# Attention scores computed transposed, softmax normalised after the product with V

### What is the reference?

```python
H, HK, D, W, CAP = (16, 4, 128, 512, 20.0)
kwin = jnp.concatenate([kprev, k], axis=3)      # 1024 keys per block of 512 queries
vwin = jnp.concatenate([vprev, v], axis=3)
scores = jnp.einsum('bhnad,bhnkd->bhnak', q, kwin) / jnp.sqrt(jnp.float32(D))
scores = CAP * jnp.tanh(scores / CAP)
prev_ok = (j < W) & (j >= a)
cur_ok = (j >= W) & (j - W <= a)
mask = cur_ok[None] | prev_ok[None] & (blk > 0)
scores = jnp.where(mask[None, None], scores, -1e+30)
p = jax.nn.softmax(scores, axis=-1)
out = jnp.einsum('bhnak,bhnkd->bhnad', p, vwin)
```

### What was edited?

The scores are made transposed: 128 keys on the partitions, 512 queries along the row, in eight key tiles (`kt`) per round. exp writes straight into `a_pT`, the mask (stored transposed) is multiplied in there, and the tile is used as it lies by two matmuls: one with a column of ones, which accumulates the denominators in a 1x512 row, and one with V. At the end of a round the denominators are inverted, spread over the 128 partitions by a matmul with a row of ones (f32), copied to SBUF and multiplied into the output as it leaves PSUM. The score matmuls run two key tiles ahead, across the end of a round. Two PSUM banks hold scores and two hold outputs. The transposes, the row sums, the scaling of the probabilities and the copies of the transposed tiles are gone.

```diff
+                        t.matmul(ps_sT[kt % 2][:, :],
+                                 kFv[:, kvh, bq * 512 + kt * 128: bq * 512 + (kt + 1) * 128],
+                                 qFv[:, h, bq * 512: (bq + 1) * 512],
+                                 start=True, stop=True).then_inc(b.tE.h, 1)
...
+                    for kt in range(8):
+                        if kt < 6:
+                            emit_sT(hi, kt + 2)
+                        else:
+                            emit_sT(hi + 1, kt - 6)
...
+                            t.wait_ge(b.vE.h, v_h0 + kt + 1)
+                            t.matmul(ps_den[0:1, :], C["onesb"][:, :], pTv[:, kt, :],
+                                     start=(kt == 0), stop=(kt == 7)).then_inc(b.tE.h, 1)
...
+                            t.matmul(ps_o[op][:, :], vv[:, bq * 4 + kt, kvh * 128:(kvh + 1) * 128],
+                                     pTv[:, kt, :], start=(kt == 0),
+                                     stop=(kt == 7)).then_inc(b.tE.h, 1)
...
+                        t.wait_ge(b.vE.h, v_h0 + 9)
+                        t.matmul(ps_rb[:, :], C["onesf"][0:1, :], dsm[0:1, :],
+                                 start=True, stop=True).then_inc(b.tE.h, 1)
...
+                            s.wait_ge(b.tE.h, sT_rec[(hi, kt)])
+                            li = s.activation(tb[:, kt % 2, :], ps_sT[kt % 2][:, :],
+                                              AF.Tanh, scale=SQ_SCALE)
+                            li.then_inc(b.sE.h, 1)
+                            s.wait_ge(b.sE.h, s_h0 + 2 * kt + 1)
+                            s.activation(pTv[:, kt, :], tb[:, kt % 2, :], AF.Exp,
+                                         scale=CAP).then_inc(b.sE.h, 1)
...
+                            v.tensor_mul(pTv[:, kt, :], pTv[:, kt, :],
+                                         maskTv[:, bq, kt, :]).then_inc(b.vE.h, 1)
...
+                        v.wait_ge(b.tE.h, den_rec[(hi, 7)])
+                        v.reciprocal(dsm[0:1, :], ps_den[0:1, :]).then_inc(b.vE.h, 1)
...
+                        v.wait_ge(b.tE.h, rb_rec[hi])
+                        v.tensor_copy(rbb[:, :], ps_rb[:, :]).then_inc(b.vE.h, 1)
...
+                        v.tensor_mul(oFv[:, h, bq * 512:(bq + 1) * 512],
+                                     ps_o[op][:, :], rbb[:, :]).then_inc(b.vE.h, 1)
```

More of the change, by code:

```diff
@@ L43, in _host_consts @@
     sin = np.sin(ang).astype(np.float32)
-    masks = np.zeros((8, 128, 1024), dtype=BF)
+    masks = np.zeros((2, 8, 128, 512), dtype=BF)
     j = np.arange(1024)[None, :]
@@ L48, in _host_consts @@
         gblk = 2 * core + bq
[L49 to L54, removed]
+        alpha = np.arange(512)[:, None]
+        m = (j >= alpha) & (j <= alpha + WIN)
+        if gblk == 0:
+            m = m & (j >= WIN)
+        masks[bq] = np.ascontiguousarray(m.T).astype(BF).reshape(8, 128, 512)
     gsel = np.zeros((16, 128, 32), dtype=BF)
@@ L1301, in emit_attn @@
                 e3 = s3.enter_context
-                tb_t = e3(nc.sbuf_tensor("a_tb", [128, 2 * 1024], F32))
-                pb_t = e3(nc.sbuf_tensor("a_pb", [128, 2 * 1024], BF16))
+                tb_t = e3(nc.sbuf_tensor("a_tb", [128, 2 * 512], F32))
                 tb = tb_t[:, :].rearrange("p (k f) -> p k f", k=2)
-                pb = pb_t[:, :].rearrange("p (k f) -> p k f", k=2)
                 pT = e3(nc.sbuf_tensor("a_pT", [128, 8 * 512], BF16))
[L1307 to L1313, removed]
+                dsm = e3(nc.sbuf_tensor("a_dsm", [1, 512], F32))
+                rbb = e3(nc.sbuf_tensor("a_rbb", [128, 512], F32))
+                ps_sT = [e3(nc.psum_tensor(f"a_pst{k}", [128, 512], F32)) for k in range(2)]
+                ps_den = e3(nc.psum_tensor("a_psd", [128, 512], F32))
+                ps_rb = e3(nc.psum_tensor("a_psrb", [128, 512], F32))
+                ps_o = [e3(nc.psum_tensor(f"a_pso{k}", [128, 512], F32)) for k in range(2)]
+                sb_masks = e3(nc.sbuf_tensor("a_masks", [128, 2 * 8 * 512], BF16))
+                maskTv = sb_masks[:, :].rearrange("p (bq kt j) -> p bq kt j", bq=2, kt=8)
                 mks = b.ds("mask")
@@ L1320, in _ @@
                     b.wait_bar(sy, a3_bar)
-                    sy.dma_start(out=C["maskv"],
-                                 in_=d["masks"].rearrange("m p j -> p m j")).then_inc(mks.h, 16)
+                    sy.dma_start(out=maskTv,
+                                 in_=d["masks"].rearrange("bq m p j -> p bq m j")
+                                 ).then_inc(mks.h, 16)
                     mks.inc(16)
@@ L1327, in emit_attn @@
                 v_attn_in = b.vE.n
[L1328 to L1416, removed]
-                        @blk.tensor
[L1419 to L1424, removed]
-                        pT_pv_t[0] = b.tE.inc()
-                        t_o = pT_pv_t[0]
-                        @blk.vector
-                        def _(v, bq=bq, h=h, t_o=t_o):
-                            v.wait_ge(b.tE.h, t_o)
-                            v.tensor_copy(oFv[:, h, bq * 512:(bq + 1) * 512],
-                                          ps_o[:, :]).then_inc(b.vE.h, 1)
-                        o_free[0] = b.vE.inc()
@@ new lines, in emit_attn, with s_h0f, v_h0f, emit_sT @@
+                heads = [(bq, h) for bq in range(2) for h in range(NH)]
+                NHD = len(heads)
+                sT_rec = {}
+                pv_rec = {}
+                den_rec = {}
+                rb_rec = {}
+                def s_h0f(hi):
+                    return sA3 + 16 * hi
+                def v_h0f(hi):
+                    return vA3 + 11 * hi
+                def emit_sT(hi, kt):
+                    if hi >= NHD:
+                        return
+                    bq, h = heads[hi]
+                    kvh = h // 4
+                    @blk.tensor
+                    def _(t, bq=bq, h=h, kt=kt, kvh=kvh, hi=hi):
+                        if hi == 0 and kt == 0:
+                            t.wait_ge(b.vE.h, v_attn_in)
+                        if kt >= 2:
+                            t.wait_ge(b.sE.h, s_h0f(hi) + 2 * (kt - 2) + 1)
+                        elif hi > 0:
+                            t.wait_ge(b.sE.h, s_h0f(hi - 1) + 2 * (kt + 6) + 1)
+                        t.matmul(ps_sT[kt % 2][:, :],
+                                 kFv[:, kvh, bq * 512 + kt * 128: bq * 512 + (kt + 1) * 128],
+                                 qFv[:, h, bq * 512: (bq + 1) * 512],
+                                 start=True, stop=True).then_inc(b.tE.h, 1)
+                    sT_rec[(hi, kt)] = b.tE.inc()
@@ new lines, in emit_attn, with _ @@
+                sA3 = b.sE.n
+                vA3 = b.vE.n
+                emit_sT(0, 0)
+                emit_sT(0, 1)
+                for hi in range(NHD):
+                    bq, h = heads[hi]
+                    kvh = h // 4
+                    s_h0 = b.sE.n
+                    v_h0 = b.vE.n
+                    assert s_h0 == s_h0f(hi) and v_h0 == v_h0f(hi)
+                    for kt in range(8):
[3 more added lines that the diff above has]
+                            emit_sT(hi + 1, kt - 6)
+                        @blk.tensor
+                        def _(t, kt=kt, v_h0=v_h0):
+                            t.wait_ge(b.vE.h, v_h0 + kt + 1)
+                            t.matmul(ps_den[0:1, :], C["onesb"][:, :], pTv[:, kt, :],
+                                     start=(kt == 0), stop=(kt == 7)).then_inc(b.tE.h, 1)
+                        den_rec[(hi, kt)] = b.tE.inc()
+                        @blk.tensor
+                        def _(t, bq=bq, kt=kt, kvh=kvh, v_h0=v_h0, op=hi % 2):
+                            t.wait_ge(b.vE.h, v_h0 + kt + 1)
+                            t.matmul(ps_o[op][:, :], vv[:, bq * 4 + kt, kvh * 128:(kvh + 1) * 128],
+                                     pTv[:, kt, :], start=(kt == 0),
+                                     stop=(kt == 7)).then_inc(b.tE.h, 1)
+                        pv_rec[(hi, kt)] = b.tE.inc()
+                    @blk.tensor
+                    def _(t, v_h0=v_h0):
+                        t.wait_ge(b.vE.h, v_h0 + 9)
+                        t.matmul(ps_rb[:, :], C["onesf"][0:1, :], dsm[0:1, :],
+                                 start=True, stop=True).then_inc(b.tE.h, 1)
+                    rb_rec[hi] = b.tE.inc()
+                    @blk.scalar
+                    def _(s, hi=hi, s_h0=s_h0):
+                        for kt in range(8):
+                            s.wait_ge(b.tE.h, sT_rec[(hi, kt)])
[5 more added lines that the diff above has]
+                                         scale=CAP).then_inc(b.sE.h, 1)
+                    b.sE.inc(16)
+                    for kt in range(8):
+                        @blk.vector
+                        def _(v, bq=bq, kt=kt, hi=hi, s_h0=s_h0):
+                            v.wait_ge(b.sE.h, s_h0 + 2 * kt + 2)
+                            if hi == 0 and kt == 0:
+                                v.wait_ge(mask_dl[0], mask_dl[1])
```

(23 more changed lines are left out.)

### Where does the old version spend its time?

The page is one execution under the profiler, slowest core; times in us unless marked ns, Lnnn a source line. Parts: engine busy times, 40 slices in busy tenths (PEclk is TensorE's granted clock), DMA queues, the critical chain, the costliest instruction groups (busy, mean ns, idle before and its releaser), DMA issues.

```text
span 8495.4 us, 73611 instructions; the slowest of 8 cores (8429.2 to 8495.4 us)
## 1 busy us (share of the span) xinstructions
PE 6005.3 (71%) x25114; PEld 2473.8 (29%) x25114; DVE 2736.4 (32%) x4438; ACT 1564.0 (18%) x2461; POOL 883.4 (10%) x772
## 2 busy tenths in 40 slices
PE   5777777677499979997998156333333549997999
PEld 1222222212134434443444123111111224443444
DVE  4555555555411221122121332433333122122121
ACT  4444444444200000000000000022222000000000
POOL 2433434343200000000000000000000000000000
PEclk6555555555579989998999577555555769998999
DMA  4343343433234434433434214100000233333433
GB/s 146 123 149 130 138 143 125 149 120 148 99 109 139 139 129 155 162 134 124 156 142 142 99 50 125 34 0 0 0 0 1 89 108 129 149 148 124 154 148 140
DMA packets 257947, 955.92 MB, mean 113 GB/s; under 512 B 110001, under 2 KB 116274, under 8 KB 158258
## 3 DMA queue, kind: packets, MB, share of 16 engines
q1 hardware_dynamic: 247506, 877.81, 29.5%
q10 hardware_dynamic: 10080, 73.40, 2.3%
HBM read 814.84 MB, written 136.31 MB: 112 GB/s over the span
## 4 chain that ended last, share of the span: by engine, by line
PE 60%; DVE 17%; DMA 9%; issue 8%; ACT 4%; POOL 1%; SPq 0%; DVEq 0%; ACTq 0%; POOLq 0%
PE f_pg L684 13%; PE f_pu L684 13%; PE f_py L860 13%; DVE q_whb L464 5%; PE q_psS L365 4%; PE q_psTH L367 3%; DVE a_ls L1385 2%; PE a_py L1505 2%; ACT a_pb L1355 2%; PE a_pspT L1398 2%; DMA q_nat<-wgu 2%; DMA cache_gu<-q_whb 1%; PE a_pso L1422 1%; DMA a_wnat<-wo 1%; PE a_pss L1369 1%
## 5 line engine op out<-in xcount | busy, mean ns | idle before, releaser
L684 PE MATMUL f_pg<-f_xn,f_wgu 128*128 128x512 bf16 x5120 | 1164.4, 387 | 127.4 <-DVE f_xn L185 127.4
L684 PE MATMUL f_pu<-f_xn,f_wgu 128*128 128x512 bf16 x5120 | 1153.1, 384 | 0.0
L860 PE MATMUL f_py<-f_h,f_wp 128*128 128x512 bf16 x5120 | 1127.3, 383 | 26.6 <-DVE f_h L702 13.7
L489 POOL TENSOR_TENSOR q_tau<-q_mm,q_sig 128x512 bf16<-128x512 bf16 x768 | 883.2, 1150 | 1393.1 <-DVE q_mm L451 1314.5
L451 DVE TENSOR_TENSOR q_mm<-q_aT,q_psTH 128x512 bf16<-128x512 bf16 x768 | 528.8, 688 | 965.0 <-PE q_psTH L367 965.0
L699 DVE CAST f_u<-f_pu 128x512 bf16<-128x512 f32 x320 | 220.1, 688 | 1872.7 <-PE f_pu L684 1872.6
L365 PE MATMUL q_psS<-q_sg,sb_bsel 32*128 32x512 bf16 x768 | 447.1, 582 | 446.4 <-DVE q_whb L464 412.7
L684 PEld LDWEIGHTS f_pg<-f_xn,f_wgu 128*128 128x128 bf16 x5120 | 508.4, 99 | 763.4 <-issue 223.1
L860 PEld LDWEIGHTS f_py<-f_h,f_wp 128*128 128x128 bf16 x5120 | 503.4, 99 | 652.0 <-issue 64.3
L684 PEld LDWEIGHTS f_pu<-f_xn,f_wgu 128*128 128x128 bf16 x5120 | 506.2, 99 | 620.6 <-issue 71.7
L1398 PE MATMUL a_pspT<-sb_idn,a_pb 128*128 128x128 bf16 x1024 | 129.5, 306 | 755.6 <-DVE a_pb L1389 755.6
(11 more groups left out here) (122 smaller groups left out, 3681.0 us busy)
## 6 DMA issues: line engine op xcount, KB each, us to landing
f_wgu<-cache_gu SPq DMA_DIRECT2D x320, 1024.0 KB, 6.9
q_nat<-wgu SPq DMA_DIRECT2D x32, 4096.0 KB, 18.2
f_wp<-cache_wp SPq DMA_DIRECT2D x90, 1024.0 KB, 8.5
f_wp<-cache_wp ACTq DMA_DIRECT2D x70, 1024.0 KB, 8.3
cache_gu<-q_whb SPq DMA_DIRECT2D x64, 1024.0 KB, 6.7
q_nat<-wp SPq DMA_DIRECT2D x16, 4096.0 KB, 16.5
cache_wp<-q_whb SPq DMA_DIRECT2D x64, 512.0 KB, 4.6
a_xnsb<-xn SPq DMA_DIRECT2D x44, 512.0 KB, 4.3
```

Of the source, the lines that this page charges most:

```text
L489: g.tensor_mul(tauv[:, pp, :], mmv[:, pp, :], sigv[:, i, :]).then_inc(b.gE.h, 1)
L684: _li = t.matmul(ps[:, :], wguv[:, sl, gu, i, hs * 128:(hs + 1) * 128], xnv[:, i, :], start=(i == 0), stop=(i == NDC - 1))
L860: _li = t.matmul(ps_y[par][:, 0:TT], wpv[:, sl, j, :], hv[:, j, :], start=(j == 0), stop=(j == 63))
```

### How long did it take before?

| what | value |
|---|---|
| time, median of 2 runs | 8613.6 us (8520.48 to 8706.72) |
| time of the profiled execution | 8496.92 us |
| span of its slowest core (core 7) | 8495.4 us |
| TensorE busy, whole span | 6005.3 us, 71% |
| VectorE busy, whole span | 2736.4 us, 32% |
| ScalarE busy, whole span | 1564.0 us, 18% |
| attention core, 100 us from 5800: TensorE, VectorE, ScalarE busy | 32.02, 38.57, 27.41 us |
| granted TensorE clock there (1 is 2.4 GHz) | 0.53 |

### What happened to the run time?

The edit saved 7.3% of the run time.

| kernel | undisturbed runs | all runs |
|---|---|---|
| before | 8459 to 8520 us | median 8705.41 us (10 runs) |
| after | 7868 to 7877 us | median 8034.15 us (11 runs) |

The ratio of the undisturbed runs is 0.927, 95% interval 0.923 to 0.932: the kernel is faster by 7.3%.

A forecast was written before the change was run, and what follows sets the result against it. Latency, not an engine, was taken to bound the attention core; 32 rounds at 14.5 us (464 us) instead of 1129 give back about 665 us, so 8530 becomes 7865, raised to 7890 us for a slower reciprocal, range 7780 to 8040.

The forecast's parts named there:

- What bounds the stage before: Attention core: latency, no engine busy for half a slice; transposes wait 6.79 us for VectorE; 32 rounds of 35.3 us, 1129 us.
- The pace of a key tile: Attention core after: ScalarE 1.25 to 1.35 us, TensorE 1.28 us; about 1.3 us a tile, eight tiles 10.4 us.
- The end of a round: Serial denominator drain, reciprocal 0.7, broadcast 1.12, copy and multiply 0.69 each, mask 0.42; about 4 us not hidden.
- The broadcast: End of a round: the f32 matmul that spreads the inverted denominators, put at 1.12 us.
- The total: Whole kernel: a usual 8530 us less about 665 us from the attention core, 7865 us, raised to 7890 us.
- The 25 us added for a slow reciprocal: End of a round: forecast set above 7865 us, as each extra microsecond of reciprocal would add 32 us.
- The way to the other side: Attention core: tiles in series at 3.6 us, tail 11, round 40, time 8760 us; within 2% 0.02, slower 0.01.

### Why was the prediction right in direction and off in its sum?

**The cause of the gain: overlap.** The kernel got faster because TensorE, which takes its work in program order, now issues scores two key tiles ahead of the uses of a tile, so that ScalarE works through while masks and matmuls follow. The attention core (the scores, softmax and product with V, 32 rounds of one head and 512 queries) fell from 1133.7 to 556.4 us. With the new operations kept and the scores put back right before their tile's uses, the kernel took 8464 us, against 8459 us for the fastest run before the change: no gain at all. With all the old operations kept and only the order of the work changed, it took 7957 us and a round 19.6 us, against 35.2 before and 17.06 with the change; with the scores alone moved ahead a round took 23.4 us. Beside that order of the old work the new operations are worth the last 2.5 us of a round, and only with an order that lets them overlap. The granted TensorE clock rose from 0.53 in a slice of the stage to 0.70. It was 0.60 in the reordered old kernel and 0.50 in the one without look-ahead, so it rose with the overlap; in the steady tiles ScalarE sets the pace and the clock adds nothing. How much of a round the clock gives elsewhere was not isolated.

**What bounds the stage before.** Said: latency and no engine; a round is 35.3 us. Right: 35.2 over all rounds, and the gain came from taking waits away.

**The pace of a key tile.** Said: about 1.3 us, from ScalarE and TensorE alike. Measured 1.21 us in the steady part, by ScalarE, without idle time between tiles. Right, 0.1 us high: the gap between tanh and exp is 0.09 us and not 0.15, and exp overlaps the next tanh. The Trainium skill, "ScalarE: Activation LUTs", section "What ACT_TABLE_LOAD costs", says that back-to-back activations overlap by some 93 ns; the trace agrees, with starts 0.54 us apart (5625.60 to 5626.14) where exp takes 0.63. TensorE, with matmuls of 0.38 us, waited 0.29 us in each such tile. Behind the gap at the end of a round, at the low clock, it took 1.48 us a tile for two tiles, where 1.28 had been said.

**The end of a round: the step that failed.** Said: the reciprocal costs 0.7 us like other passes over 1x512, the broadcast 1.12 us, and about 4 us of the whole serial end (these two, two VectorE passes of 0.69 and a mask of 0.42) stay open, so that a round takes 14.5 us and the stage gives back 665 us. Measured: a round of 17.06 us and 577 us given back, 88 less. The term that was mis-sized is the reciprocal: 3346 ns, nearly five times the assumed 0.7. That is 2.65 us a round, 85 us in all, practically the missing sum. With a 0.68 us pass in its place the round took 13.6 us and the kernel 7763 to 7765 us, 105 us less; had the reciprocal cost what was assumed, the forecast would have been too careful by 0.9 us a round. It was priced by other passes of its length, 0.69 us. The one reciprocal of the attention core in the profile before was short:

```profile
L1387 DVE RECIPROCAL a_ls<-a_ls 128x1 f32<-128x1 f32 x128 | 21.0, 164 | 13.9 <-DVE a_ls L1385 0.9
```

Neither tells what a reciprocal costs per element of a row. An estimate from the two reciprocals: (3346 - 164)/511 is 6.2 ns for each element, against (679 - 164)/511, about 1.0 ns, for a plain pass, if that starts as cheaply.

The Trainium skill, "VectorE: DVE Perf Modes", section "First, the fixed hardware budget", says that VectorE's reciprocal is an iterative division with a repeat count of 8, where an addition needs one slice. The trace agrees in kind: by the estimate above it costs about six times as much per element.

**Smaller misses in the same place.** The broadcast was priced from one record of 1122 ns, but a f32 matmul of that form leaves two (x6 for three layer-norm tiles, x64 for 32 rounds), 2.04 us together. And a load of the activation table, 1283 ns, stands at the start of every round; it was left out, though the trace before shows it:

```profile
5840.86 1.28 ACT L1348 ACT_TABLE_LOAD   x1 [9.59 <-PE a_pss L1369]
```

The forecast also counted one score matmul of the next round ahead of this end; the kernel has two tiles out by then, and ScalarE works on both while the reciprocal runs. Tiles of 1.21 us instead of 1.3 and these two tiles work the other way, and with the cheap pass, the second record and the load in place, the round of 13.6 us was still below 14.5.

**The total.** Predicted 7890 us, measured 7868 to 7877 us: that the two lie so close is luck. The stage gave 88 us less than said, which alone would have put the sum of 7865 us at 7953. But the sum started at 8530 us, a start that no run shows, where the kernel before took 8459 to 8520, and beside its fastest run this cancels 70 us. The 25 us added for a slow reciprocal were meant for this risk and were less than a third of the 85 that it cost. As a ratio the forecast was 7890/8613.6 = 0.916 from the stated median, outside the measured 0.923 to 0.932: the gain was forecast too large. From its own start of 8530 it was 0.925.

**The way to the other side.** Said: if the two score buffers do not let tiles overlap, each tile pays 3.6 us in series, the tail adds 11, and the time is 8760 us (counted from 8613.6 us; from the forecast's own start of 8530 it would be 8680). They do let tiles overlap. Without the look-ahead the price of a tile was indeed 3.64 us, but a round was 35.7 us and not 40, with 6.6 us for the tail, so even that would have ended level with before.

### What carries over to other kernels?

Where no engine is busy for half of a stage and a wait returns with the period of the loop, look first at the order in which an in-order engine gets its work: with all the old operations kept, a new order of the work was worth 86% of what the rewrite gave a round, and moving the next scores ahead alone 65%. The rewrite also changed the layout and dropped four operations. Ahead of moving a normalisation to the end of a loop, price its reciprocal in the shape it will have there, since one row of 512 on a single partition cost 3.35 us here, and look at what stands behind it in each engine's queue. A gap made by one slow operation can cost more than itself, if TensorE comes back from it at the low clock: 2.67 us less of reciprocal gave back 3.3 us a round.

### What did the runs show of the hardware?

- A VectorE reciprocal of 1x512 f32 takes 3346 ns, all 32 within 3 ns (3344 to 3347); a multiplication of the same row by a constant takes 679 ns, a 128x1 reciprocal 164 ns.
- After 3.28 us without work TensorE ran the broadcast at 1122 ns a record, and matmuls of 512 columns at 0.61 us, and later in the round at 0.38. With the gap cut to about 0.6 us the same records took 687 ns in the mean. The granted clock of 100 us slices was 0.70 with the reciprocal and 0.76 to 0.77 without it; 0.50, in the kernel without look-ahead, is the lower level of 1.2 GHz throughout. The Trainium skill, "TensorE: Matmul & The Clock Gate", section "What's actually happening", says that the clock knows two levels and that activity releases the higher. The trace agrees on the levels: matmuls of one shape take 0.61 us or 0.38, and 0.58 to 0.63 throughout where the granted clock is 0.50. The busy time of a stage alone does not tell the level: TensorE was busy 41% of the time in that kernel at 0.50, and 31% in the kernel before at 0.53.
- A load of the activation table comes back once a round, though tanh and exp are the only functions used in the stage: x32 and 1283 ns in each kernel. Where ScalarE waits for scores, the load starts only when they are there and delays the round by its own length (the kernel before, 5840.86 us); with tiles ready it runs ahead of them (the kernel after, 5623.62 us), and there ScalarE sits idle for 3.49 us later anyway.
- What was not tried: moving the end of a round behind more scores of the next one. The 3.49 and 1.76 us that ScalarE waits there are its largest open times in the stage.
